# Probabilities times values as fp32 products, with one exponential per unit and no filler products

### What is the reference?

```python
q = _split_heads(query @ Wq.T + bq)
k = _split_heads(key @ Wk.T + bk)
v = _split_heads(value @ Wv.T + bv)
scores = jnp.einsum('bhqd,bhkd->bhqk', q, k)
scores = scores * tau[:, :, None, None] + delta[:, None, None, :]
scores = scores / jnp.sqrt(jnp.asarray(DK, scores.dtype))
p_attn = jax.nn.softmax(scores, axis=-1)
x = jnp.einsum('bhqk,bhkd->bhqd', p_attn, v)
...
x = x + attention(_layernorm(x), ctx_1024)        # residual
x = x + experts(_layernorm(x))                    # router: top 2 of 8
```

### What was edited?

The exponentials are written once per unit, in fp32, to a buffer that holds all four units of a batch. V is kept in fp32. Each head is one fp32 product, where it was three fp16 products. The subtractions that made the low halves of the probabilities (VectorE, and GpSimd for the first unit) and of V (VectorE) are gone. The filler products are gone, and the waits in front of them. The rest of the kernel is as it was.

```diff
--- before.py
+++ after.py
@@ -96,8 +96,8 @@
         xT = sb("xT", [P, 4, KT, 2 * S], fp16)
         qkc = sb("qkc", [P, 4, KT, 2 * S], fp16)
         QK = sb("QK", [P, 2, 2, H // 2, 2 * S], fp16)
-        V = sb("V", [P, 2, 2, 2, H, DK + 1], fp16)
-        PT = sb("PT", [P, 3 * 1024])
+        V = sb("V", [P, 2, 2, H, DK + 1])
+        PT = sb("PT", [P, 2048])
         mx = sb("mx", [P, H])
         mm = sb("mm", [P, P], fp16)
         mT = sb("mT", [P, S], fp16)
@@ -126,8 +126,7 @@
         rparts = flatPT[0:E + 4, 512:768].bitcast(fp16).rearrange("p (r d) -> p r d", r=2)
         dparts = flatPT[0:B, 768:896].bitcast(fp16).rearrange("p (r s) -> p r s", r=2)
 
-        P32 = PT[:, 0:1024].rearrange("p (a n) -> p a n", a=2)
-        PH, PL = [PT[:, r * 1024:(r + 1) * 1024].bitcast(fp16).rearrange("p (h n) -> p h n", n=S) for r in (1, 2)]
+        P32 = PT[:, 0:2048].rearrange("p (h n) -> p h n", n=S)
 
         flatxb = xb[:, :, :, :].rearrange("p a b d -> p (a b d)")
         hot = flatxb[:, 0:256].rearrange("p (c e b) -> p c e b", c=2, e=E)
@@ -138,7 +137,7 @@
         hot_tile = flatQK[:, 0:2 * B * NS].rearrange("p (i j) -> p i j", j=NS)
 
         notfirst = stage[:, 0, 0:E * B // 2].bitcast(fp16)
-        b2r = V[0:2, :, :, :, :, :].rearrange("p r a b h d -> p (r a b h d)")[:, 0:E * D]
+        b2r = V[0:2, :, :, :, :].rearrange("p a b h d -> p (a b h d)").bitcast(fp16)[:, 0:E * D]
         hot_slot = flatPT[:, 0:2048].bitcast(fp16)\
             .rearrange("p (i r) -> p i r", r=P)
         hot_val = flatQK[:, 2 * B * NS:2 * B * 4 * NS].rearrange("p (i v j) -> p i v j", v=3, j=NS)
@@ -172,8 +171,8 @@
             wT_ps wT_hi wT_lo bc_ps bc_ready delta_split delta_stored rows_split rows_stored rows_in
             tau_ready tau_in rows32_in ident_ready b2_moved zeros_stored w_hi w_lo
             ln1_stats rstd1 xb_ready xn_ready xT_ps cT_ps xh_ready ch_ready xl_ready cl_ready q_ps k_ps
-            qh_ready kh_ready ql_ready kl_ready v_ps vh_ready vl_ready q_stored k_stored
-            s_ps m_red mm_ready mT_ps mT_ready st_ps exp_done pv_used po_ps on_ready oT_ps oh_ready ol_ready
+            qh_ready kh_ready ql_ready kl_ready v_ps v_ready q_stored k_stored
+            s_ps m_red mm_ready mT_ps mT_ready st_ps exp_done po_ps on_ready oT_ps oh_ready ol_ready
             y_ps x1_ready ln2_stats rstd2 xn2_ready x2T_ps x2T_ready r_ps sc_ready
             c_setup c_pool c_ln1 c_rs1 c_mm c_on c_ln2 c_rs2 c_route
             notfirst_ready mask_ready gap_ready e_ready rank_ps hot_ready slot_ps routed
@@ -184,7 +183,7 @@
         stack_ready = [sem(f"stack_ready{i}") for i in range(2)]
         x1_stored = [sem(f"x1_stored{i}") for i in range(2)]
         xn2_stored = [sem(f"xn2_stored{i}") for i in range(2)]
-        pl_ready = [sem(f"pl_ready{i}") for i in range(4)]
+        pv_used = [sem(f"pv_used{i}") for i in range(3)]
         w_loaded = [sem(f"w_loaded{i}") for i in range(2)]
         rows_in = [sem(f"rows_in{i}") for i in range(2)]
         block = stack.enter_context(nc.Block())
@@ -448,12 +447,6 @@
                                    bob[:, :].unsqueeze(1).to_broadcast([P, 2, D]), ALU.add)\
                     .then_inc(s["xb_ready"], 1)
 
-            def exp_lo(b, u):
-                pool.wait_ge(s["exp_done"], 4 * b + u + 1)
-                pool.tensor_tensor(PL[:, 4 * u:4 * u + 4, :].rearrange("p h n -> p (h n)"), P32[:, u % 2, :],
-                                   PH[:, 4 * u:4 * u + 4, :].rearrange("p h n -> p (h n)"), ALU.subtract)\
-                    .then_inc(pl_ready[u], 1)
-
             def rstd_2(b):
                 link = chain(pool, "c_rs2", b)
                 own_wait(pool, "ln2_stats", b + 1)
...
@@ -566,20 +555,17 @@
                 wait(act, name + "_stored", 48 * g)
                 copy(qkc[:, n, :, :], ps[:, :].rearrange("p (k n) -> p k n", k=KT)).then_inc(s[name + "h_ready"], 1)
 
-            def v_hi(g, p):
+            def v_out(g, p):
                 act.wait_ge(s["v_ps"], g + 1)
                 wait(act, "po_ps", 2 * (g - 1))
-                copy(V[:, 0, p, :, :, 0:DK], pA[:, :].rearrange("p (b h d) -> p b h d", b=2, d=DK))\
-                    .then_inc(s["vh_ready"], 1)
+                copy(V[:, p, :, :, 0:DK], pA[:, :].rearrange("p (b h d) -> p b h d", b=2, d=DK))\
+                    .then_inc(s["v_ready"], 1)
 
             def exps(b, u):
 
-                if u in (0, 3):
-                    wait(act, ("pv_used", "po_ps")[u // 3], b)
-                wait(act, pl_ready[(u + 2) % 4], b + u // 2)
+                wait(act, "po_ps" if u == 3 else pv_used[u], b)
                 act.wait_ge(s["st_ps"], 4 * b + u + 1)
-                act.activation(P32[:, u % 2, :], psST[u % 2][:, :], ACT.Exp)
-                act.activation(PH[:, 4 * u:4 * u + 4, :], psST[u % 2][:, :].rearrange("p (h n) -> p h n", h=4), ACT.Exp)\
+                act.activation(P32[:, 4 * u:4 * u + 4, :], psST[u % 2][:, :].rearrange("p (h n) -> p h n", h=4), ACT.Exp)\
                     .then_inc(s["exp_done"], 1)
 
             def oT_hi(b):
...
@@ -682,8 +668,7 @@
             dve.memset(kvrow[:, :, :], 0.0)
             dve.memset(mm[:, :], 0.0)
             dve.memset(xn2[:, 0, :], 0.0).then_inc(s["zeroed"], 1)
-            dve.memset(V[:, 0, :, :, :, DK], 1.0)
-            dve.memset(V[:, 1, :, :, :, DK], 0.0)
+            dve.memset(V[:, :, :, :, DK], 1.0)
             def ln_1_stats(g):
                 dve.wait_ge(x_loaded, 16 * (g + 1))
                 for i in range(2):
@@ -745,11 +730,6 @@
                 dve.tensor_tensor(qkc[:, n + 1, :, :], k2(ps[:, :]), qkc[:, n, :, :], ALU.subtract)\
                     .then_inc(s[name + "l_ready"], 1)
 
-            def v_lo(g, p):
-                dve.wait_ge(s["vh_ready"], g + 1)
-                dve.tensor_tensor(V[:, 1, p, :, :, 0:DK], pA[:, :].rearrange("p (b h d) -> p b h d", b=2, d=DK),
-                                  V[:, 0, p, :, :, 0:DK], ALU.subtract).then_inc(s["vl_ready"], 1)
-
             def maxima(b, u):
 
                 dve.wait_ge(s["s_ps"], 4 * b + u + 1)
@@ -766,12 +746,6 @@
                 dve.scalar_tensor_tensor(out=mml, in0=twice, scalar=-1.0, in1=mmh,
                                          op0=ALU.mult, op1=ALU.subtract).then_inc(s["mm_ready"], 1)
 
-            def exp_lo(b, u):
-                dve.wait_ge(s["exp_done"], 4 * b + u + 1)
-                dve.tensor_tensor(PL[:, 4 * u:4 * u + 4, :].rearrange("p h n -> p (h n)"), P32[:, u % 2, :],
-                                  PH[:, 4 * u:4 * u + 4, :].rearrange("p h n -> p (h n)"), ALU.subtract)\
-                    .then_inc(pl_ready[u], 1)
-
             def heads_out(b):
 
                 dve.wait_ge(s["po_ps"], b + 1)
@@ -812,8 +786,6 @@
                     b = 2 * t - 2 + bb
                     new, att, ahead = has(t, 0, G), batch_in(t, bb, 0), batch_in(t, bb, -1)
                     if bb == 0:
-                        if batch_in(t, bb, 1):
-                            exp_lo(b - 1, 3)
                         if ahead:
                             maxima(b + 1, 0)
                         if new:
@@ -824,14 +796,10 @@
                             heads_out(b - 1)
                         if ahead:
                             maxima(b + 1, 1)
-                        if att:
-                            exp_lo(b, 1)
                         if batch_in(t, bb, 1):
                             oT_lo(b - 1)
                         if batch_in(t, bb, 2):
                             ln_2(b - 2, bb)
-                        if att:
-                            exp_lo(b, 2)
                         if new:
                             qk_lo(t, 0, pA, "q")
                         if new and known(t) and t == 0:
@@ -847,20 +815,13 @@
                             score(b - 2)
                     else:
                         if batch_in(t, bb, 1):
-                            exp_lo(b - 1, 3)
                             heads_out(b - 1)
                         if batch_in(t, bb, 2):
                             ln_2(b - 2, bb)
-                        if att:
-                            exp_lo(b, 1)
                         if batch_in(t, bb, 1):
                             oT_lo(b - 1)
-                        if new:
-                            v_lo(t, p)
                         if ahead:
                             maxima(b + 1, 0)
-                        if att:
-                            exp_lo(b, 2)
                         if has(t, 0, G - 1):
                             ctx_lo(t + 1)
                         if ahead:
@@ -1019,7 +980,7 @@
             def turn_x(g):
 
                 pe.wait_ge(s["xn_ready"], g + 1)
-                wait(pe, "vl_ready", g)
+                wait(pe, "v_ready", g)
                 if known(g) and g == 0:
                     pe.wait_ge(s["bc_ready"], 1)
                 for k in range(KT):
@@ -1106,14 +1067,11 @@
 
                 if u == 0:
                     wait(pe, "on_ready", b)
```

(33 more changed lines are left out.)

### What did one profiled run look like?

One profiled execution on the slowest core, in us unless ns is written; L12 is line 12 of the kernel. 1 busy time (PEld: TensorE's weight loads), 2 busy tenths in 40 slices (PEclk: granted clock), 3 DMA queues, 4 the chain that ended last, 5 costly groups with the idle time before them and its releaser, 6 DMA issues.

```text
span 614.9 us, 14010 instructions
## 1 busy us (share of the span) xinstructions
PE 474.4 (77%) x4685; PEld 368.9 (60%) x4686; DVE 358.7 (58%) x687; ACT 230.0 (37%) x464; POOL 255.9 (42%) x268
## 2 busy tenths in 40 slices
PE   2536768686767676777126999999999999999990
PEld 2423445464545454545025888888888888888870
DVE  6216678777878787864762654553564564554430
ACT  2314646464646464542003432332332342342310
POOL 6214536353636363821005254445445445444332
PEclk9756879777979797965556999999999999999996
DMA  4354555555545554501002122223222222223122
GB/s 125 124 160 133 152 149 163 153 158 145 166 146 162 145 163 131 147 18 35 9 1 69 27 42 47 43 43 50 43 43 43 51 43 43 51 43 45 18 27 26
DMA packets 44401, 51.98 MB, mean 85 GB/s; under 512 B 4499, under 2 KB 40843, under 8 KB 44365
## 3 DMA queue, kind: packets, MB, share of 16 engines
q1 hardware_dynamic: 35532, 39.44, 22.6%
q0 software_dynamic: 8832, 12.06, 12.1%
HBM read 34.69 MB, written 16.80 MB: 84 GB/s over the span
## 4 chain that ended last, share of the span: by engine, by line
PE 61%; DVE 21%; DMA 6%; issue 5%; ACT 4%; SPq 1%; POOL 1%; DVEq 0%; ACTq 0%; POOLq 0%
PE bank L1003 26%; PE bank L1295 20%; DVE mx L756 3%; DVE mm L764 3%; ACT PT L582 2%; DVE PT L771 2%; PE bank L1272 2%; PE bank L1153 2%; DVE rs L700 2%; PE bank L1292 2%; PE bank L1085 1%; DMA QK<-q_dram 1%; DMA out_dram<-xn,wr 1%; DMA q_dram<-qkc 1%; PE bank L1090 1%
## 5 line engine op out<-in xcount | busy, mean ns | idle before, releaser
L1295 PE MATMUL bank<-w2h,QK 128*128 x736 | 128.5, 273 | 0.0
L1003 PE MATMUL bank<-xT,w1h 128*128 128x256 f16 x736 | 123.8, 275 | 0.0
L1003 PE MATMUL bank<-xT,w1l 128*128 128x256 f16 x368 | 101.2, 275 | 0.0
L1295 PE MATMUL bank<-w2l,QK 128*128 x368 | 100.3, 273 | 0.0
L669 ACT ACTIVATE PT<-bank,bcols 128x256 f32<-128x256 f32 x184 | 77.1, 470 | 55.3 <-PE bank L1003 55.3
L542 ACT ACTIVATE xT<-bank 128x512 f16<-128x512 f32 x39 | 23.3, 598 | 165.1 <-PE bank L1272 139.0
L1295 PEld LDWEIGHTS bank<-w2h,QK 128*128 128x128 f16 x736 | 71.9, 98 | 13.3
L1003 PEld LDWEIGHTS bank<-xT,w1h 128*128 x736 | 72.7, 99 | 8.8
L984 DVE TENSOR_TENSOR QK<-PT,QK 128x512 f16<-128x512 f32 x92 | 63.7, 692 | 7.6
L982 DVE CAST QK<-PT 128x512 f16<-128x512 f32 x92 | 40.7, 442 | 30.7 <-ACT PT L669 26.5
L771 DVE TENSOR_TENSOR PT<-PT 128x512 f16<-128x512 f32 x48 | 37.4, 779 | 32.4 <-ACT PT L582 32.3
(11 more groups left out here) (178 smaller groups left out, 819.8 us busy)
## 6 DMA issues: line engine op xcount, KB each, us to landing
stage<-in_L_ffn_W_dram SPq DMA_DIRECT2D x32, 512.0 KB, 4.9
k_dram<-qkc SPq DMA_DIRECT2D x24, 128.0 KB
QK<-k_dram SPq DMA_DIRECT2D x16, 192.0 KB
q_dram<-qkc SPq DMA_DIRECT2D x24, 128.0 KB
QK<-q_dram SPq DMA_DIRECT2D x16, 192.0 KB
xn_dram<-xn SPq DMA_DIRECT2D x17, 128.0 KB, 3.6
xin<-in_x_dram SPq DMA_DIRECT2D x8, 256.0 KB, 3.9
cin<-in_ctx_dram SPq DMA_DIRECT2D x8, 256.0 KB, 5.3
```

What stands on the lines that cost most here:

```text
L1003: ins = pe.matmul(ps, lhs(a, k), rhs(b_, k), start=first and k == 0 and i == 0, stop=last and k == KT - 1 and i == 2)
L1295: ins = pe.matmul(ps, (hh, hl)[a][p][:, c, i * P:(i + 1) * P], (w2h, w2l)[b_][:, bass.ds(e2 * (FC * D) + c * D, D)], start=False, stop=(c ...
```

### What were the times without the change?

| | |
|---|---|
| median of 3 runs | 615.15 us (610.77 to 617.29) |
| the profiled execution | 616.65 us, span 614.9 us |
| TensorE / VectorE / ScalarE / GpSimd busy | 77% / 58% / 37% / 42% |
| mean granted TensorE clock | 0.863 |
| attention stage | to about 262 us of the span |
| expert stage | from about 290 us to the end |

### What happened to the run time?

Run time went up by 6.8%.

The changed kernel took 660.9 us (median of four runs, 652.8 to 663.4) against 613.8 us of the kernel before beside it: a difference of medians of 47 us. Two of the four runs were disturbed (663.0 and 663.4 us), and without them the mean is 655.8 us, 42 us more than before, a ratio of 1.068 with an interval of 1.055 to 1.082; differences from the changed kernel are therefore given as a range, reckoned from 655.8 and from 660.9 us.

The account below looks back on a forecast made before the run. No engine was full; a chain of waits alternating between VectorE and TensorE bounded the attention stage. Added fp32 products cancel the gain, leaving a clock loss of 4 to 16 us, less a little: 622 us, between 598 and 646.

Parts of the forecast that it names:

- what the removed work is worth: Attention stage: earlier maxima give about 1 us in a step's first batch, subtractions and an exponential some 1.5 in the second.
- the price of a unit: Probabilities-times-values on TensorE: four fp32 products take about 0.75 us, 0.45 more per unit, and twice that at the low clock.
- how much of the new products lies on the path, and at which clock: About four of a step's eight units on the chain, one or two at low clock: 2 to 2.5 us, cancelling the gain.
- the clock: Attention stage without fillers: second batch also begins at the low clock, costing 0.5 to 2 us per step, 4 to 16 overall.
- The other way that the prediction named: Attention stage: fp32 products hold the clock at 0.89, shorter VectorE queue gives 2 us per step: 600 us; faster, chance 0.28.
- weighing the fillers against the new products by time: TensorE, per step: fourteen fillers of about 0.21 us go, 3 us in all; fp32 products put back 3.6 us.

### Why was the prediction wrong: the new products let TensorE set the pace, at a clock that stayed low?

**The main cause.** The kernel became 42 to 47 us slower because the products of probabilities and values are now fp32, and the fp32 products lengthen TensorE's work twice: by themselves and by going with a lower clock. With the whole change but three fp16 products in place of the fp32 one it took 610.4 us; as changed it took 656 to 661 us. Of those 45 to 50 us, about 13 are mere length: nine fp16 products per head, which hold TensorE 0.90 to 0.98 us per unit of four heads where three take about 0.3, gave 623.7 us. (These kernels also leave out the low halves of probabilities and V.) The other 32 to 37 us came with the fp32 products alone, at about the same length at the high clock (0.81 us). They double at the low clock (1.73 us against 0.98), and the granted clock of the stage was 0.60 to 0.63, where it was 0.75 to 0.78 with nine fp16 products. Even sixteen per head, 1.7 us per unit, left it at 0.70 to 0.73. How the 32 to 37 us divide between the doubled units and the slower rest of TensorE's work was not measured.

**The accounts.** Starting from the kernel before (615.4 us in those runs), the shorter work of the other engines gave 15 us (600.6 us, fp16 products, fillers kept). The fp32 products then cost 30 us (631.0 us), and leaving the fillers out another 25 to 30 us (656 to 661 us), each give or take some 5 us, as the kernel with fp32 products and fillers varied from 624.5 to 639.0. Taken in another order the fillers are worth 7 us, in the kernel before (622.4 us without them), so the last term belongs in great part to fp32 products and missing fillers together.

**Nearly right: what the removed work is worth.** The prediction had VectorE's subtractions and one exponential per unit give about 2.5 us per step of two batches, 20 us over eight steps. The runs showed 15 with the fillers and 12 without.

**Right: the price of a unit.** It put four fp32 products at 0.75 us, from the router's fp32 products, and twice that at the low clock. The trace after has 0.81 and 1.73 us, a little more. The Trainium skill, "TensorE: Matmul & The Clock Gate", section "Weight-path perf modes — Fast Weight Load (FWL) and DoubleRow", says that the fast load of weights is used when there are 128 weights and their type is not FP32. By that rule the traces agree: one load of the probabilities took 99 ns in fp16 and 252 ns in fp32, as means over 60 to 240 us. At the same clock the difference stays: 95 to 98 ns against 190 to 192 ns at the high clock, 102 to 113 against 288 to 333 at the low. The rows of the means:

```profile
L1077 PEld LDWEIGHTS bank<-V,PT 128*128 128x128 f16 x542 | 18.8, 99 | 4.3 <-issue 3.3
```

```profile
L1073 PEld LDWEIGHTS bank<-V,PT 128*128 128x128 f32 x318 | 53.2, 252 | 3.5 <-issue 2.7
```

The first of these is the kernel with three fp16 products and short work, without fillers; the second is the changed kernel.

**Wrong: how much of the new products lies on the path, and at which clock.** The prediction held that four of a step's eight units lie on the chain of waits, one or two of them at the low clock, so 2 to 2.5 us more per step, which would just cancel the gain. Taking work off VectorE and adding it to TensorE moved the chain to TensorE. In the kernel before, the chain passed one unit in the step from 142.35 to 173.08 us. In the changed kernel it ran through TensorE alone for the 15 us from 133.90 to 149.28, with three units in it, and passed five units in the step from 133.90 to 171.02. So the count was only one too low, but the clock was wrong: these five took 1.82, 1.52, 0.80, 1.83 and 1.29 us, three of them at or near the price of the low clock and a fourth partly. That is 7.3 us, and 6.3 us in the next step, where four units at 0.75 us with one or two doubled make 3.75 to 4.5. The sum was also set too low by its own terms: less 0.3 us for each unit of fp16 products, 3.75 to 4.5 us leaves 2.55 to 3.3, not 2 to 2.5. With the fillers kept, a step at a clock of 0.89 took 30.3 us, about 1 us more than with three fp16 products and the same short work, and one at 0.75 took 33.9 us, 4 us more. So what costs is the work at the low clock, these units and the rest of TensorE's products, more than the place of the units on the path.

**Wrong in size: the clock.** The prediction expected the second batch of a step to begin at the low clock and gave that 0.5 to 2 us per step, 4 to 16 us in all. The fillers left out of the kernel before cost 7 us, and 10 us with fp16 products and short work, so for fp16 products the size was right. Beside fp32 products they were worth 25 to 30 us, 3 to 4 us per step: the clock fell from 0.85 to 0.62 over 60 to 240 us, and not only the start of a batch was slow. The other way that the prediction named, that fp32 products keep TensorE active enough to hold the clock at 0.89, failed too: in the stretch for which it was 0.89 before, 135 to 165 us, it was 0.57. In the changed kernel TensorE was busy without a break from 133.90 to 147.40, at the low clock throughout:

```profile
133.90:147.40 13.50, 13.50 (x93) 10.66 (x94) 5.34 (x15) 4.86 (x9) 3.96 (x5) 0.50 0.53 151
```

A pair of projection products still takes 0.63 us at 146.92; it takes 0.38 us at 147.50. The clock rose there within a run of fp16 products that had begun at 144.19, the longest of this batch up to then without an fp32 one. It had fallen at about 130.4 us, after TensorE had been busy for all of 127 to 130 us at the high clock, with 0.21 us idle just before. With nine fp16 products per head the batch that began at 128.00 was at the high clock by 134, after one unit. The same page of the Trainium skill, section "What's actually happening", says that "activity releases the throttle". By that rule the trace agrees only in part: instructions with no idle time listed between them did not release it for 13 us here.

**Wrong: weighing the fillers against the new products by time** (3 us of TensorE's time away, 3.6 us put back). The runs show that the same time on TensorE goes with different clocks. With sixteen fp16 products per head TensorE was busy 54.4 of 60 us at a clock of 0.73, as changed 53.2 of 60 us at 0.60.

**What stays open.** That fp32 products and the low clock go together is shown by the runs. Whether it is the type itself or the slower way these products go through at the low clock (1.73 us per unit, with loads of weights and products busy all the time) can't be told apart, since no run changed the one without the other.

### What carries over to other kernels?

When work is moved from the other engines to TensorE, price the new products at both clocks and lay the batch out again: with a stationary operand of 128 x 128 and 17 columns to move, four fp32 products took 0.81 us at the high clock and 1.73 us at the low, twelve fp16 products 0.3 us at either. The chain of the kernel before says which units count only as long as no engine becomes the one that sets the pace: it passed about one unit per step before the change and five after it. Test a filler or a split in the company it is in, since the same fillers were worth 7 us beside fp16 products and 25 to 30 us beside fp32 ones.

The shorter work was a gain by itself: with one fp16 exponential, three fp16 products and the fillers it took 600.6 us against 615.4. That kernel leaves out the low halves of the probabilities and of V.

### What did the runs show of the hardware?

- Products this small in fp16 are nearly independent of the clock: 36 of them held TensorE 0.98 us at the low clock and 0.90 us at the high one. In fp32 a product shows as two loads and two products, and eight such pairs took 1.73 and 0.81 us.
- A busy TensorE is no sign of a high clock. It was busy 89% of a stretch of 60 us at a mean granted clock of 0.60, and in the kernel before 73% of 180 us (131.46 us of 60 to 240) at 0.85. In the changed kernel it was busy all of 13.5 us on end, 133.90 to 147.40, at 0.50.
